# Decay exponents of a state-space mixer: the triangular mask moved into the contraction, two 64-column tiles per head

**Profiler page.** One profiled execution on the slowest core, in us unless ns is written; L12 is line 12 of the kernel. 1 busy time (PEld: TensorE's weight loads), 2 busy tenths in 40 slices (PEclk: granted clock), 3 DMA queues, 4 the chain that ended last, 5 costly groups with the idle time before them and its releaser, 6 DMA issues.

```text
span 1551.1 us, 24909 instructions; the slowest of 8 cores (1546.6 to 1551.1 us)
## 1 busy us (share of the span) xinstructions
PE 1402.9 (90%) x7267; PEld 629.6 (41%) x7267; DVE 959.8 (62%) x1230; ACT 812.6 (52%) x1164; POOL 422.9 (27%) x563
## 2 busy tenths in 40 slices
PE   2588899999888786999999999999889899999997
PEld 0233344443444333444444444444334344444443
DVE  4766656666796556568536863786567654534556
ACT  3355445544554556577437743764453664554552
POOL 0011111211222364536724672355343000000000
PEclk9799999999999988899999999999999999999999
DMA  9766486578743635333553454345705201400055
GB/s 266 230 147 170 99 172 134 146 193 212 235 163 104 182 112 137 89 100 105 150 163 100 111 156 158 103 119 163 224 20 183 78 0 55 136 1 1 1 167 186
DMA packets 89896, 204.45 MB, mean 132 GB/s; under 512 B 12404, under 2 KB 21912, under 8 KB 87800
## 3 DMA queue, kind: packets, MB, share of 16 engines
q1 hardware_dynamic: 73976, 148.99, 33.4%
q0 software_dynamic: 14336, 52.21, 13.0%
q10 hardware_dynamic: 1456, 1.67, 0.5%
HBM read 171.99 MB, written 53.87 MB: 146 GB/s over the span
## 4 chain that ended last, share of the span: by engine, by line
PE 74%; DVE 8%; issue 7%; ACT 5%; DMA 3%; POOL 2%; DVEq 0%; SPq 0%; ACTq 0%; POOLq 0%
PE ps L499 36%; PE ps L573 13%; PE ps L725 7%; PE ps L584 3%; PE ps L695 2%; DMA xh<-xin 1%; PE ps L646 1%; ACT ybuf L1397 1%; PE ps L647 1%; PE ps L431 1%; PE ps L411 1%; PE ps L417 1%; PE ps L452 1%; DVE hb L839 1%; DMA wi<-winb 1%
## 5 line engine op out<-in xcount | busy, mean ns | idle before, releaser
L499 PE MATMUL ps<-hb,wbuf 128*128 128x512 bf16 x1536 | 355.6, 390 | 20.5 <-DVE hb L839 10.8
L499 PE MATMUL ps<-ybuf,wbuf 128*128 128x512 bf16 x1536 | 343.7, 381 | 11.6 <-DVE hb L964 3.5
L573 PE MATMUL ps<-hb,wi 128*128 128x512 bf16 x1120 | 266.3, 386 | 11.5 <-DMA wi<-winb 7.2
L499 PEld LDWEIGHTS ps<-hb,wbuf 128*128 128x128 bf16 x1536 | 150.0, 100 | 218.4 <-issue 54.4
L499 PEld LDWEIGHTS ps<-ybuf,wbuf 128*128 128x128 bf16 x1536 | 149.1, 98 | 198.1 <-issue 24.2
L1380 ACT ACTIVATE ybuf<-ps,bc_sb 128x512 bf16<-128x512 f32 x192 | 128.5, 682 | 170.0 <-PE ps L499 169.8
L964 DVE SCALAR_TENSOR_TENSOR hb<-ps,bc_sb,hb 128x512 bf16<-128x512 f32 x192 | 140.1, 748 | 91.9 <-PE ps L499 91.7
L573 PEld LDWEIGHTS ps<-hb,wi 128*128 128x128 bf16 x1120 | 109.1, 99 | 146.5 <-issue 26.1
L1397 ACT ACTIVATE ybuf<-ybuf,lnb_sb,lnw_sb 128x512 bf16<-128x512 bf16 x192 | 138.5, 801 | 0.3
L916 DVE TENSOR_TENSOR sqb<-ybuf 128x2048 bf16<-128x2048 bf16 x48 | 57.8, 1222 | 123.4 <-ACT ybuf L1380 123.4
L1693 POOL DMA_DIRECT2D wdq<-wbuf x48 | 27.2, 567 | 331.2 <-DVE wbuf L883 203.5
(11 more groups left out here) (186 smaller groups left out, 1977.8 us busy)
## 6 DMA issues: line engine op xcount, KB each, us to landing
wi<-winb SPq DMA_DIRECT2D x140, 256.0 KB, 3.2
qi<-wqt SPq DMA_DIRECT2D x32, 512.0 KB, 8.7
xh<-xin SPq DMA_DIRECT2D x16, 1024.0 KB, 11.2
wo<-woutb SPq DMA_DIRECT2D x64, 256.0 KB, 3.7
wdq<-wbuf POOLq DMA_DIRECT2D x48, 256.0 KB, 6.9
wbuf<-wdq SPq DMA_DIRECT2D x48, 256.0 KB, 6.5
out<-xh POOLq DMA_DIRECT2D x10, 1024.0 KB, 6.7
cd<-cdgb SPq DMA_DIRECT2D x72, 128.0 KB, 2.1
```

Of the source, the lines that this page charges most:

```text
L499: mm = e.matmul(out=bank(G % 3), lhsT=wtile(call, w, dc)[:, och * 128:och * 128 + 128], rhs=hchunk(dc, t) if which == 1 else ychunk(n, dc) ...
L573: mm = e.matmul(out=ubank(u), lhsT=wslot(u)[:, dc * 128:(dc + 1) * 128], rhs=hchunk(dc, t), start=dc == 0, stop=dc == 7)
```

**Starting point.**

- median of the runs: 1554.26 us
- profiled execution, its own time: 1552.96 us
- its span (slowest core): 1551.1 us
- TensorE matmul busy: 1402.9 us, 90%
- VectorE busy: 959.8 us, 62%
- ScalarE busy: 812.6 us, 52%
- GpSimd busy: 422.9 us, 27%
- mask matmuls, line 646: 128, 390 ns each with latency
- exponent matmuls, line 647: 128, 390 ns each with latency
- exp(A) matmuls, line 668: 64, 390 ns each with latency

**Task.**

```python
x = x + 0.5 * ffn(layernorm(x))          # 3 blocks of two 1024x1024 4-bit linears with LoRA
x = x + attn(layernorm(x))               # the mixer below
x = x + 0.5 * ffn(layernorm(x))
# mixer: in-projection to z, xBC, dt; causal convolution of 4 taps; SiLU; then per head (32 heads of 64)
A_cum = cumsum(A * dt)
Lmat = exp(A_cum[l] - A_cum[s]) where s <= l, else 0
Yd   = einsum('bclhn,bcshn,bhcls,bcshp->bclhp', C, B, Lmat, x)
Yoff = einsum('bcshn,bchpn,bhcs->bcshp', C, states_in, exp(A_cum))
y = layernorm((Yd + Yoff) * silu(z)) @ W_out
```

**Patch.** The exponents of a head are made by two matmuls of 64 columns of weights each, one for each half of the 128 source tokens, with 88 rows of contraction: 12 rows that pick A_cum of the head out of four heads' rows in the moving tile, 12 rows with minus the block indicator against A_cum of the source tokens, and 64 rows with the identity against the mask. The moving tile `drhs` (three buffers) serves four heads; its first 12 rows are filled by a transfer from DRAM for every two pairs. exp(A) is made by two 64-column matmuls with 32 rows, from a column of the identity broadcast as weights. `asp_d` is stored head by head by three transfers in the place of one; exp(A) is ahead of the projections, transposes are ahead of the output matmuls; the first two weight sets of the second feed-forward stage are loaded during tile 3's first loop.

```diff
@@ pe_decay
+        G = t * 8 + j // 2
+        if j % 2 == 0:
+            e.wait_ge(s["arf%d" % (G % 3)], 16 * (G // 3 + 1))
         for h in (2 * j, 2 * j + 1):
...
-            e.matmul(out=bank(4 + h % 2), lhsT=idb_sb[:], rhs=mneg_sb[:], start=True, stop=False)
-            e.matmul(out=bank(4 + h % 2), lhsT=elhs[0:108, h * 128:(h + 1) * 128],
-                     rhs=third(arhs, t)[0:108, :], start=False, stop=True).then_inc(s["emm"], 1)
+            for x in range(2):
+                mm = e.matmul(out=bank(4 + h % 2)[x * 64:x * 64 + 64, :],
+                              lhsT=elhs[0:88, h * 128 + x * 64:h * 128 + x * 64 + 64],
+                              rhs=drhs[0:88, (G % 3) * 1024 + x * 512:(G % 3) * 1024 + x * 512 + 512],
+                              start=True, stop=True)
+            mm.then_inc(s["emm"], 1)
@@ pe_ea
-        e.matmul(out=ubank(u), lhsT=elhs[0:96, 2 * j * 128 + 64: 2 * j * 128 + 192],
-                 rhs=third(expa, t)[0:96, :], start=True, stop=True).then_inc(s["eamm"], 1)
+        for hh in range(2):
+            mm = e.matmul(out=ubank(u)[hh * 64:hh * 64 + 64, :],
+                          lhsT=idb_sb[0:32, 2 * j + hh:2 * j + hh + 1].to_broadcast([32, 64]),
+                          rhs=half(expa, t)[0:32, :], start=True, stop=True)
+        mm.then_inc(s["eamm"], 1)
@@ pe_mixer, first loop (act_mixer likewise: act_ea ahead of act_pre)
                     pe_decay(e, t, j)
+                    pe_ea(e, t, j)
                     for u in units[j]:
                         pe_proj(e, u)
                     pe_off(e, t, j)
-                    pe_ea(e, t, j)
...
+                    if n < 4 and j >= 3:
+                        pe_xp(e, n, j - 3)
                     if j:
                         pe_yd(e, t, j - 1)
-                    if n < 4 and j >= 3:
-                        pe_xp(e, n, j - 3)
@@ pool_acum (arhs now one buffer)
-            e.dma_start(out=asp_d[t], in_=ar[0:96, :]).then_inc(s["asp%d" % (t % 2)], 16)
+            for r in range(3):
+                e.dma_start(out=asp_d[t].rearrange("(h r) l -> r h l", r=3)[r],
+                            in_=ar[32 * r:32 * r + 32, :]).then_inc(s["asp%d" % (t % 2)], 16)
@@ new on SyncE's queue; sp_dfill is called at ("ea", t, j) for even j
+    def sp_dfill(e, t, g):
+        G = t * 8 + g
+        if g == 0:
+            e.wait_ge(s["asp%d" % (t % 2)], 48 * (t // 2 + 1))
+        if G >= 3:
+            e.wait_ge(s["emm"], 4 * (G - 2))
+        e.dma_start(out=drhs[0:12, (G % 3) * 1024:(G % 3) * 1024 + 1024]
+                    .rearrange("p (x l) -> p x l", x=2),
+                    in_=asp_d[t, 12 * g:12 * g + 12, :].unsqueeze(1).to_broadcast([12, 2, 512])
+                    ).then_inc(s["arf%d" % (G % 3)], 16)
+        if t == 3 and g == 2:
...
+            for dc in range(8):
+                sp_wpart(e, 0, dc)
+        if t == 3 and g in (3, 4):
+            for dc in range(4):
+                sp_wpart(e, 1, 4 * (g - 3) + dc)
@@ sp_mixer
-                if u == ("o", 3, 0):
...
-                    sp_w(e, 0)
-                    sp_w(e, 1)
@@ host inputs
+    eind = np.zeros((88, 32, 128), np.float32)
+    for h in range(32):
+        eind[3 * (h % 4):3 * (h % 4) + 3, h, :] = 1.0
+        eind[24:88, h, 0:64] = np.eye(64)
+        eind[24:88, h, 64:128] = np.eye(64)
```

More of the change, by code:

```diff
@@ L21 @@
 NWO = 5
-NMCONST = 16 * 8
+NMCONST = 16 * 7
 SEMS = ("c_small", "c_la", "c_lb", "prep", "bmm", "bmean", "sc0", "sc1", "scl", "laa", "c_sm2", "q0",
@@ L36 @@
         "wof0", "wof1", "wof2", "wof3", "wocc", "wosc", "womm", "wocen", "wost0", "wost1", "oscl",
-        "asp0", "asp1", "yq", "hs", "lq", "cvmm", "xbs", "cdl0", "cdl1", "cdl2", "wo2", "wo3", "wo4")
+        "asp0", "asp1", "arf0", "arf1", "arf2", "yq", "hs", "lq", "cvmm", "xbs", "cdl0", "cdl1", "cdl2", "wo2", "wo3", "wo4")
 def build_program():
@@ L65, in build_program @@
     trimask = din("trimask", [128, 128], BF16)
-    mneg = din("mneg", [128, 512], BF16)
+    mneg = din("mneg", [64, 1024], BF16)
     onesbf = din("onesbf", [128, 128], BF16)
@@ L69, in build_program @@
     i96 = din("i96", [96, 64], BF16)
-    eind = din("eind", [96, 32 * 128], BF16)
+    eind = din("eind", [88, 32 * 128], BF16)
     qind = din("qind", [12, 512], BF16)
@@ L93, in build_program @@
     tri_sb = sb(st, "tri_sb", [128, 128], BF16)
-    mneg_sb = sb(st, "mneg_sb", [128, 512], BF16)
     onesf_sb = sb(st, "onesf_sb", [128, 128])
@@ L178, in build_program @@
         elhs = sb(mst, "elhs", [128, 32 * 128], BF16)
-        arhs = sb(mst, "arhs", [128, 3 * 512], BF16)
-        expa = sb(mst, "expa", [128, 3 * 512], BF16)
+        arhs = sb(mst, "arhs", [128, 512], BF16)
+        expa = sb(mst, "expa", [128, 2 * 512], BF16)
         gms = sb(mst, "gms", [128, 2 * 512], BF16)
+        yos = sb(mst, "yos", [128, 2 * 512], BF16)
+        yts = sb(mst, "yts", [128, 512], BF16)
         xdec = sb(mst, "xdec", [128, 2 * DI], BF16)
@@ L209, in build_program @@
         eas = sb(mst, "eas", [128, 2 * 512], BF16)
-        yos = sb(mst, "yos", [128, 2 * 512], BF16)
-        yts = sb(mst, "yts", [128, 2 * 512], BF16)
         gvar = sb(mst, "gvar", [128, 512])
         grr = sb(mst, "grr", [128, 512])
+        drhs = sb(mst, "drhs", [128, 3 * 1024], BF16)
     def loop1_units(t):
@@ L259, in mixer_order @@
                 for j in range(16):
+                    order.append(("ea", t, j))
                     order += units[j]
-                    order.append(("ea", t, j))
                     if j:
@@ L321, in half @@
         return buf[:, (t % 2) * 512:(t % 2) * 512 + 512]
-    def third(buf, t):
-        return buf[:, (t % 3) * 512:(t % 3) * 512 + 512]
     def wohalf(i):
@@ L593, in pe_tok @@
         o = ubank(u)
-        ar = third(arhs, t)
+        ar = arhs[:]
         for q in range(4):
@@ L642, in pe_decay @@
             if h == 0:
-                e.wait_ge(s["mrows"], 64)
+                e.wait_ge(s["mrows"], 48)
                 e.wait_ge(s["elhs"], 64 * (t + 1))
                 e.wait_ge(s["sadd"], 16 * (t + 1))
-            e.matmul(out=bank(4 + h % 2), lhsT=idb_sb[:], rhs=mneg_sb[:], start=True, stop=False)
-            e.matmul(out=bank(4 + h % 2), lhsT=elhs[0:108, h * 128:(h + 1) * 128],
-                     rhs=third(arhs, t)[0:108, :], start=False, stop=True).then_inc(s["emm"], 1)
+            for x in range(2):
[4 more added lines that the diff above has]
+            mm.then_inc(s["emm"], 1)
     def pe_off(e, t, j):
@@ L1211, in dve_y @@
         e.wait_ge(s["yo"], k + 1)
-        e.tensor_tensor(out=half(yts, k), in0=bank(6), in1=half(yos, k),
+        if k:
+            e.wait_ge(s["yg"], k)
+        e.tensor_tensor(out=yts[:], in0=bank(6), in1=half(yos, k),
                         op=OP.add).then_inc(s["ya"], 1)
@@ L1220, in dve_y @@
                 wait_store(e, i)
-        e.tensor_tensor(out=yb[:, j * 512:(j + 1) * 512], in0=half(yts, k),
+        e.tensor_tensor(out=yb[:, j * 512:(j + 1) * 512], in0=yts[:],
                         in1=zslot(t, j), op=OP.mult).then_inc(s["yg"], 1)
@@ L1270, in dve_mixer @@
         dve_hook(e, 0, 2)
-        e.memset(ap=expa[:], constant=0.0)
         for q in range(4):
@@ L1530, in act_expa @@
         e.wait_ge(s["scan"], 4 * t + 4)
-        if t >= 3:
-            e.wait_ge(s["eamm"], (t - 2) * 16)
-        e.activation(out=third(expa, t)[0:32, :], in_=acum[0:32, :], func=AF.Exp
+        if t >= 2:
+            e.wait_ge(s["eamm"], (t - 1) * 16)
+        e.activation(out=half(expa, t)[0:32, :], in_=acum[0:32, :], func=AF.Exp
                      ).then_inc(s["expa"], 1)
@@ L1630, in act_mixer @@
                     act_expe(e, t, j)
+                    act_ea(e, t, j)
                     for u in units[j]:
                         act_pre(e, n, u[2])
-                    act_ea(e, t, j)
                     if j:
@@ L1761, in pool_acum @@
             e.wait_ge(s["expa"], t + 1)
-            if t >= 3:
-                e.wait_ge(s["emm"], (t - 2) * 32)
-                e.wait_ge(s["asp%d" % ((t - 3) % 2)], 16 * ((t - 3) // 2 + 1))
+            if t:
+                e.wait_ge(s["tokmm"], t)
+                e.wait_ge(s["asp%d" % ((t - 1) % 2)], 48 * ((t - 1) // 2 + 1))
             e.tensor_copy(out=ar[0:96, :], in_=acum[0:96, :]).then_inc(s["spa"], 1)
@@ L1792, in pool_elhs @@
     def pool_elhs(e, t):
-        e.wait_ge(s["asp%d" % (t % 2)], 16 * (t // 2 + 1))
+        e.wait_ge(s["asp%d" % (t % 2)], 48 * (t // 2 + 1))
         if t:
@@ L1796, in pool_elhs @@
         for q in range(4):
-            e.dma_start(out=elhs[96 + 3 * q:99 + 3 * q, :].rearrange("p (h l) -> p h l", h=32),
-                        in_=asp_d[t].rearrange("(r h) (q l) -> q r h l", r=3, q=4)[q]
+            e.dma_start(out=elhs[12 + 3 * q:15 + 3 * q, :].rearrange("p (h l) -> p h l", h=32),
+                        in_=asp_d[t].rearrange("(h r) (q l) -> q r h l", r=3, q=4)[q]
                         ).then_inc(s["elhs"], 16)
```

(44 more changed lines are left out.)

**Predicted.** TensorE was taken as the fullest engine in the first three tiles (4.58 us steps); 48 steps saving 0.28 us each give 13.5 us, the fourth tile, fills and weight load nothing: 1541 us, range 1532 to 1552 us.

**After the run.** The edit hardly moved the run time (+0.45%).

The changed kernel takes 1561.41 us (median of 4 runs, 1559.86 to 1563.75) against 1554.49 us: 1.0045 times the time before, 95% interval 1.0028 to 1.0062. It is 7 us slower where 13 us less were forecast.

A forecast was written before the change was run, and what follows sets the result against it.

The forecast's parts named there:

- Two halves run side by side, so two slots go: Decay exponents, first three tiles: two 512-column slots of four go, 0.43 us per pair, 21 us at most.
- exp(A) keeps its one slot: The row for exp(A), now two halves as well, still takes one slot per head pair.
- The other engines leave two thirds: First three tiles: VectorE and waits leave 0.28 us of 0.43 us per step, 13.5 us over 48 steps.
- Nothing gained in the fourth tile: TensorE waits 0.48 us for VectorE in every 2.46 us step, so shorter matmuls only lengthen that wait.
- The fills of the moving tile cost nothing: 32 transfers of 24 KB, issued two or more steps ahead, cost nothing on the path.
- halves that don't overlap: Exponents keep four slots, exp(A) takes one more: 14 us, 3.5 us hidden in fourth tile, 1565 us; slower overall 0.08.
- The lowered clock: Smaller rival: emptier TensorE has its clock lowered in the fourth tile, a few us; slower overall 0.08.

**Why the prediction was wrong.**

The prediction was 1541 us, 13.5 us less than before: two full slots of four less per pair of heads in three tiles, two thirds of it kept, nothing else on the path. The kernel takes 1561.41 us, 1.0045 times the time before.

The main cause of the measured outcome is TensorE's granted clock: it is at half for longer. Over the fourth tile's loop it is 0.54 (0.93 before), over the first two 0.95 and 0.94 (0.98 and 1.00 before), on the slowest cores. In the first tile's loop the cores with 9.2 to 9.7 us at half clock took 91.0 to 91.3 us, the cores with 3.4 us 87.5 to 87.8 us. The second tile's loop took 89.3 us (median), with 5.7 us or more at half clock on every core; where the same tiles were given 128 rows, the cores without half clock took 85.9 to 86.5 us. With 1.1 us in the fourth tile (44.6 against 43.5 us) that is an estimate of 3.5 + 3 + 1 = 7.5 us, as much as the kernel got slower.

What lowers the clock is in part shown. The new matmuls use 88 and 32 rows of contraction where the old ones used 128, 108 and 96. With 128 rows for the exponents alone, with nothing else changed in count, order or shape, the clock over the fourth tile's loop rose from 0.54 to 0.70; with 128 rows in both it was 0.91, and that kernel took 1554.04 us, 1.0004 times the time of the kernel before. That is 6.4 to 7.4 us less than with few rows; up to 3.6 us of that may be a change of tile shape that fell away as well. In the second tile's loop, though, five of its eight cores still had 6.0 to 9.6 us at half clock. It isn't lack of work: with full-width matmuls added ahead of the new ones TensorE was busy 56.80 of 62 us in the fourth tile's loop and the clock stayed at 0.53. These added matmuls use 128 rows too, so why a few small tiles hold the clock down stays open. The Trainium skill ("TensorE: Matmul & The Clock Gate", "What's actually happening") has the clock set by how busy TensorE has been; in these runs being busy in time was not enough.

The second cause is the program order, 4.4 us: put on the kernel before alone it gave 1.0029, and the transposes ahead of the output matmuls alone gave 1.0032. The two causes aren't apart: the longer wait of the transposes stands just ahead of a stretch at half clock in the first two tiles.

Step by step:

- "Two halves run side by side, so two slots go." Right. Four 64-column matmuls hold TensorE 0.43 us where the next group has the same shape (128 rows in both), against 0.87 us for the four full ones.
- "exp(A) keeps its one slot", and 0.43 us a step are free. Here the sum was mis-sized. Each change of tile shape costs 0.11 us: the kernel before with only exp(A) split in halves had steps of 4.80 us and not 4.58. The changed kernel has one such change more than the one before, so TensorE's own need falls from 4.58 to 4.58 - 0.43 + 0.11 = 4.26 us. The trace has steps of 4.25 us where nothing waits. With exp(A) and the transposes put back to their old places in the changed kernel there were four more changes than before, and the step was 4.59 us, nothing saved, at 1574.78 us in all. The Trainium skill ("TensorEngine Tiling (Array Packing)", "Key Properties") says that changing the tiling mode, and not just the tile, drains TensorE; the trace agrees, with 0.11 us.
- "The other engines leave two thirds." A step late in the third tile's loop measured 4.38 us, 0.12 us above TensorE's need: the transposes start 0.99 us after the convolutions there, and 0.87 us in the steps of 4.25 us, as they wait for VectorE. In the third tile, at full clock in both kernels, the loop is 2.6 us shorter, 3 x 2.6 = 7.8 us if all three had followed, against the 13.5 us forecast.
- They didn't follow: the loops of the first and second tile took 91.0 and 89.3 us and not 88.4 and 87.2 us. In their ninth step the transposes wait for VectorE, 2.5 us in the second tile against 1.25 us before, and the step takes 8.4 us there (median of the cores; 7.8 us with the order alone, 6.9 us before); half clock comes behind it. On the slowest core TensorE idles 9.5 us of 91 in the first tile (5.8 of 90 before). Even at full clock little is kept: the second tile's loop took 85.9 to 86.5 us on the cores without half clock with 128 rows, against 86.6 to 88.1 us on such cores before. The prediction had this saving at two thirds of 0.43 us in every one of the 48 steps, and the clock at full. These tiles also hold the work on dt and A_cum of the tile after next; that this makes the wait was read, not tested.
- "Nothing gained in the fourth tile." Right in size (44.6 us in both), but not for the reason given: not VectorE but TensorE at half clock filled the step of 2.52 us. The group sums behind it took 8.8 us and not 7.1. With 128 rows in both matmuls the loop took 43.5 us, and the new order alone, at full clock, 42.5 us.
- "The fills of the moving tile cost nothing." Nothing speaks against it: no idle time ahead of the exponents is ended by a transfer.
- The way to the other side that was named, halves that don't overlap, didn't happen. The lowered clock was named, but as a few microseconds in the fourth tile alone and for a TensorE with less to do; its cost in the first two tiles, about 3.5 and 3 us, and the order, 4.4 us alone, stood in the sum at nothing. These are the steps that turned the sign.

Left open: the first tile's loop started 2.8 us later in the changed kernel and 0.7 to 1.3 us later in its variants, with other waits and half-clock stretches ahead of it; no run isolates this.

**What to carry to other kernels.**

Two matmuls on 64-column tiles side by side take one slot, but each change between full width and tiles, or from tiles of 88 or 128 rows to tiles of 32, has to be paid (0.11 us here, a quarter of the 0.43 us saved per pair of heads): put matmuls of one shape side by side, and count the changes before counting the slots. Few rows of contraction are no saving when the slot is the same; here they went with a lower granted clock, and padding them to 128 rows with real or zero weights brought the time from 1.0045 to 1.0004 times that of the kernel before. Compare the cores of one execution by their time at half clock: it shows what the clock costs without a second kernel. Reordering for the sake of the shapes puts a group with a wait of its own ahead of others: read which wait it has, and try the order alone.

**What the runs showed of the hardware.**

- Granted clock and rows: 0.54 over the fourth tile's loop with matmuls of 88 and 32 rows in 64-column tiles, 0.70 with 128 and 32, 0.91 with 128 and 128, each on its slowest core, at the same number and order of matmuls. The rows added to exp(A) had zero weights and went with a higher clock all the same.
- A loop that keeps TensorE busy can stay at half clock: from 4 to 5 us behind its start to its end, in loops of 44.6 and 62.3 us, the second with TensorE busy 56.80 of 62 us.
- Time at half clock costs about half of itself or a little more where TensorE is the fullest engine: 9.2 to 9.7 us of it and not 3.4 made the first tile's loop 3.5 us longer (91.1 against 87.6 us), and 3.4 us made the third tile's loop 82.0 to 82.3 us and not 79.9 us, with exp(A) at full width in the changed kernel.
- A change of tile shape costs 0.11 us: 0.33 us against 0.22 to 0.24 between groups; 88 rows to 32 rows at the same 64 columns counts as one (0.54 against 0.43 us).
- One pair of 64-column halves per step with 96 rows left the clock at 1.00 in the fourth tile's loop.
